# Second-layer scores over three banks, issued one tile further ahead, in the two draining steps

### What does this kernel compute?

```
x = x + topk32_attention(layernorm(x), ctx)      # layer 0
x = x + moe_top2_of_8(layernorm(x)) + shared     # layer 0
x = x + rope_attention(layernorm(x), ctx)        # layer 1: softmax(Q K / 4) V, then W_o
x = x + fp6_quantised_linear(layernorm(x))       # layer 1
```

### What does the change do?

In a step without `att0` the scores of `att1` went in turn to `S1` and `S0[0]`, those of tile t at tick 2t. Now they go in turn to `S1`, `S0[0]` and `S0[1]`: tiles 0 and 1 at tick 0, and after that tile k/2 + 1 at each even tick k. The wait for the exponential that frees the bank is for three tiles back instead of two. Everything else keeps its place.

```diff
         def s1_bank(st, t):
-            return S1 if st.batch(0) or t % 2 == 0 else S0[0]
+            return S1 if st.batch(0) else (S1, *S0)[t % 3]
...
                 else:
-                    wait(pe, e1_ready, b.n(NT, max(t - 1, 0)))
+                    wait(pe, e1_ready, b.n(NT, max(t - 2, 0)))
                     if t == 1 and st.batch(1):
                         pe.wait_ge(e0_ready, NT * BATCH)
                 scores(s1_bank(st, t), QB1, K1, t).then_inc(s1_full, 1)
...
                     if att1 and k % 2 == 0 and not att0:
-                        if k // 2 < NT:
-                            scores1(st, k // 2)
+                        for t in ((0, 1) if k == 0 else (k // 2 + 1,)):
+                            if t < NT:
+                                scores1(st, t)
                         if k >= 4:
                             weighted1(st, k // 2 - 2)
```

### What did one profiled run look like?

How to read it: one execution, slowest core, us unless ns; L and a number is a source line. 1 busy time by engine, 2 the same in 40 slices (tenths; PEclk the granted TensorE clock), 3 DMA queues, 4 the chain that set the end, 5 groups by cost and what they waited for, 6 DMA issues and landing times.

```text
span 1267.4 us, 28595 instructions
## 1 busy us (share of the span) xinstructions
PE 1037.8 (82%) x8388; PEld 710.9 (56%) x8388; DVE 1047.1 (83%) x3249; ACT 754.1 (60%) x1690; POOL 681.2 (54%) x1032
## 2 busy tenths in 40 slices
PE   4567879797987989799888989889797988978874
PEld 2335556565655656465565656556564656655542
DVE  3887888998989898799889899889988998998333
ACT  1554557475755757476665757566574755656542
POOL 2634544465655746465563657456473746656541
PEclk9687999999999999999999999999998998989997
DMA  6400000001000000100000010000001000000000
GB/s 193 149 13 27 16 26 19 16 13 35 14 21 28 19 16 15 34 14 20 28 22 15 16 33 13 21 28 20 18 17 31 13 23 25 8 24 9 13 8 6
DMA packets 25873, 34.21 MB, mean 27 GB/s; under 512 B 3394, under 2 KB 23146, under 8 KB 25706
## 3 DMA queue, kind: packets, MB, share of 16 engines
q1 hardware_dynamic: 25706, 32.18, 8.3%
HBM read 22.97 MB, written 1.64 MB: 19 GB/s over the span
## 4 chain that ended last, share of the span: by engine, by line
PE 63%; DVE 12%; issue 10%; ACT 8%; POOL 5%; DMA 1%; SPq 0%; DVEq 0%; ACTq 0%; POOLq 0%; another core or an unknown queue 0%
PE PA L442 15%; PE PB L442 12%; PE TB L479 8%; PE S L442 8%; PE S0a L442 6%; PE C L442 6%; PE S0b L442 5%; DVE V L1127 5%; DVE R L1148 3%; ACT XE L852 1%; ACT PT L761 1%; PE PA L503 1%; DVE XN L959 1%; ACT E L923 1%; POOL QB L1201 1%
## 5 line engine op out<-in xcount | busy, mean ns | idle before, releaser
L1148 DVE MATCH_REPLACE8 R<-V,R 128x361 f32<-128x361 f32 (+1 forms) x624 | 318.7, 517 | 0.0
L1127 DVE MAX8 V<-R 128x8 f32<-128x361 f32 (+1 forms) x624 | 300.4, 518 | 2.5
L1215 POOL TENSOR_TENSOR WT<-E,ER 128x361 f32<-128x361 f32 (+1 forms) x208 | 198.2, 954 | 123.4 <-ACT ER L783 92.1
L761 ACT ACTIVATE PT<-TB 128x384 f32<-128x384 f32 (+1 forms) x416 | 198.6, 477 | 92.9 <-PE TB L479 92.2
L1227 POOL TENSOR_SCALAR nb<-V 128x1 f32<-128x1 f32 (+1 forms) x208 | 38.6, 192 | 276.2 <-DVE V L1127 264.6
L442 PE MATMUL S<-K,QB 128*128 128x361 f32 (+1 forms) x424 | 167.9, 484 | 13.2 <-POOL K L1257 6.8
L1057 DVE TENSOR_REDUCE nb<-S 128x1 f32<-128x361 f32 (+1 forms) x196 | 101.5, 518 | 62.6 <-PE S L442 62.5
L783 ACT ACTIVATE ER<-R,nb 128x361 f32<-128x361 f32 (+1 forms) x208 | 122.7, 594 | 15.5 <-issue 13.8
L923 ACT ACTIVATE E<-S,nb 128x361 f32<-128x361 f32 (+1 forms) x196 | 110.4, 563 | 35.2 <-DVE nb L1057 33.7
L479 PE MATMUL TB<-ident_sb,E 128*128 128x128 f32 (+1 forms) x624 | 106.1, 279 | 26.7 <-ACT E L923 24.8
L479 PE MATMUL TB<-ident_sb,WT 128*128 128x128 f32 (+1 forms) x624 | 105.8, 280 | 22.9 <-POOL WT L1215 22.3
(11 more groups left out here) (165 smaller groups left out, 2124.2 us busy)
## 6 DMA issues: line engine op xcount, KB each, us to landing
ctxT<-in_ctxT SPq DMA_DIRECT2D x32, 361.0 KB, 3.5
KS<-KP SPq DMA_DIRECT2D x32, 180.5 KB, 2.1
PT<-in_w_up SPq DMA_DIRECT2D x4, 704.0 KB, 5.7
PT<-in_w_down SPq DMA_DIRECT2D x8, 256.0 KB, 3.6
Xin<-in_x SPq DMA_DIRECT2D x16, 100.0 KB
QR<-QR SPq DMA_DIRECT2D x32, 50.0 KB, 1.9
out<-X SPq DMA_DIRECT2D x16, 100.0 KB
PT<-in_w_down SPq DMA_DIRECT2D x8, 96.0 KB, 3.8
```

Source lines behind the costliest of these rows:

```text
L761: last = nc.scalar.activation(dst, src, func if bias is None else ACT.Identity, **({} if bias is None else {"bias": bias}))
L1127: ins = nc.vector.max(out=V8[0:n, q, r, :], in_=src)
L1148: ins = nc.vector.match_replace(out=r_of(t)[0:n, :], in_to_replace=V8[0:n, q, r, :], in_values=src, imm_value=GONE)
L1215: nc.gpsimd.tensor_tensor(WT[q][0:n, 0:KEYS], E[q][0:n, :], ER[q][0:n, :], ALU.subtract).then_inc(w0_ready, 1)
```

### What were the times without the change?

| what | value |
| --- | --- |
| median time | 1275.74 us |
| profiled execution, its time and span | 1269.18 us, 1267.4 us |
| busy: VectorE, TensorE, ScalarE, GpSimd | 1047.1, 1037.8, 754.1, 681.2 us |
| 1170 to 1217 us (first draining step): TensorE, ScalarE, VectorE busy | 38.69, 25.58, 15.64 us |
| 1217 to 1247 us (second draining step): the same | 22.18, 13.54, 10.24 us |
| granted clock of TensorE in these two stretches | 1.00 and 0.94 |

### What happened to the run time?

Change in run time: +0.56%.

The changed kernel took 1281.16 us (median of 20 runs, 1270.36 to 1299.35) against 1275.49 us for the kernel before (20 runs, 1265.06 to 1292.49): a ratio of 1.0056 with a 95% interval of 1.0029 to 1.0083, slower by some 7 us with 4 to 11 in the interval. Both kernels scatter over more than 25 us from run to run, and the ratios leave out the disturbed runs.

The account below looks back on a forecast made before the run. The prediction took a TensorE-ScalarE ring, not the scores, to set the pace in the draining steps. From 0.6 + 0.6 + 0.4 - 0.2 it summed about 1.4 us more, so 1277 us, range 1273 to 1284.

Parts of the forecast that it names:

- There is no wait for scores to take away: Both draining steps: ScalarE stood idle for a maximum only once, 3.8 us at the first tile.
- The ring: Last draining step: TensorE transposes, ScalarE copies out, then takes the next exponential; sets the 1.60 us pace, without the scores.
- The gain of at most 0.2 us: Both draining steps: the most that issuing scores earlier could save.
- A second tile's scores at the start of a step delay what hangs on it, 0.6 us in each step: Tick 0 of both draining steps: extra scores precede turning back the sums and the first transposes; 0.6 us each in the sum.
- the row read beforehand: Timeline of the second draining step before the change: the chain went through the displaced work at tick 0, 1.08 us.
- The seam tile beside a weighted sum costs 0.4 us: Seam tile's four matmuls (1.22 us for 0.61) meet a weighted sum; ring slack some 0.15 us, so about 0.4 us lost.
- The strongest way to slower: Both draining steps: displacement paid at each of 13 tiles, 16 us, time 1292 us; chance 0.04 for slower by over 1%.

### Why was the prediction right in its range and short in its sum?

The forecast was 1277 us with a range of 1273 to 1284 and 0.93 on a change within 1%. The median of 1281.16 us lies in the range and the ratio of 1.0056 within 1%. The sum behind it, 1.4 us, was too small for the some 7 us of that ratio: the range held the result by its width.

**The main cause of the loss is the order of matmuls on TensorE in the last two steps of the pipeline that have a second-layer attention (the draining steps), together with a lower granted clock.** Issuing the scores one tile ahead puts matmuls in front of urgent ones in two places of each step: at the start of the step, where two tiles' scores stand instead of one's, and at the seam tile (four score matmuls instead of two), which now meets a weighted sum. These add 0.49 + 0.60 us in the first step and 0.78 + 0.47 us in the second, 2.34 us, in the first trace of the changed kernel. Its two draining steps are 3.23 us longer than before, in a second trace 6.0 us (51.42 + 30.80 against 49.58 + 26.63); the rest over the displaced work goes with the clock. With the three banks alone, each tile's scores at their old tick, the steps take 49.58 and 26.62 us, as before, and the ratio is 0.9979 (0.9945 to 1.0013).

The clock and the times of all runs say the same of the whole kernel. In the runs that the ratios compare and whose clock is on record, the mean granted clock was 0.930 in the changed kernel and 0.926 where the scores run ahead from tile 5 on, both with the seam tile moved. It was 0.934 in the kernel before, and 0.935 both with the banks alone and with the lead given back before the seam. A straight line through these 112 runs, time against clock, gives an estimate: the changed kernel is 2.1 us slower at equal clock (1.2 to 3.0), about the price of the order, and 0.01 of the clock is worth some 10 us, so the other 4 of the 6 us between the means of these runs go with the clock. The slowdown shows where the seam tile is moved (ratios 1.0056, 1.0034 and 1.0054), and not where it keeps its old tick (0.9979 and 0.9994).

- *There is no wait for scores to take away: right.* The ring of transposing a tile, copying it out, taking the next exponential and transposing that kept its period of 1.60 us. The maxima now lie 2.62 us ahead of their exponential instead of 0.85 us, and nothing starts sooner. The gain of at most 0.2 us did not come: the stretch between the transposes of tiles 1 and 2 of the second step, where the chain has one more late maximum, is 1.81 us before and after. VectorE takes this maximum only behind its norm of the sums, at 1226.52 us before and at 1238.07 us after, though the changed kernel has the scores ready at 1234.77 us: its own order holds it, not the scores.
- *A second tile's scores at the start of a step delay what hangs on it, 0.6 us in each step: right, with sizes of 0.49 us in the first step and 0.78 us in the second.* For the second step the row read beforehand had 1.08 us, and the sum took 0.6. There the matmuls at the start ran at half clock: the first two took 1.54 us after a wait of 3.79 us, where in the kernel before they took 0.85 us after one of 2.89 us. The delay was 2.01 us in the second trace of the change, where the half clock lasted longer, 1.01 us with the change in the second step alone, and 0.70 us with the lead given back before the seam.
- *The seam tile beside a weighted sum costs 0.4 us: the term of the sum that was mis-sized.* It was counted once, from the ring of the second step, though both steps have a seam. It measured 0.47 us there and 0.60 us in the first step, 1.07 us in all. With the lead given back before the seam both are gone. With the scores ahead only from tile 5 on both are there in the same size, while the first step's start is as before. TensorE takes matmuls strictly in turn; the Trainium skill says so too, in "TensorE: Matmul & The Clock Gate", section "Step-by-step: what each phase is for", where only weight loads are pulled ahead of running matmuls. The trace agrees: the transposes start at 1199.96 us, right behind the four seam matmuls from 1198.08 and the weighted sum from 1199.32.
- *No term for the clock: the step that was missing.* In the first draining step the granted clock was 1.00 in four traces with the old order there and 0.96 in both of the change. It was 0.97 with the lead given back before the seam and 0.93 with the scores ahead from tile 5 on. With the half clock the changed kernel lost 0.74 to 0.79 us more between the seam and the DMA that swaps the queries (1.88 - 1.09 and 1.83 - 1.09 us); ten matmuls of the mixture of experts took 0.99 us there instead of 0.61. In the second step the clock was 0.95 in one trace of the change and 0.83 in the other. For the same 179 matmuls TensorE was busy 2.90 us longer in the latter, and the step was 2.83 us longer.
- *The strongest way to slower, a displacement paid at all 13 tiles of both steps (16 us): it did not happen.* Between the transposes of tiles 1 and 3 there are 3.41 us with and without the lead; besides the two places only the last, short tile pays, 0.10 us in the second step.
- *The 12.0 us between the two profiled spans are no measure of the change.* 8.9 us lie ahead of the draining steps, where the instructions are the same. That part took 1170.54, 1176.95 and 1180.17 us in three traces with the old order, and 1179.42 and 1170.76 us in the two of the change, so the scatter is as large within a kernel as between the two.

What stays open is the last part of the size. The traces give 3.1 and 6.5 us for everything from the first displaced matmul to the end; the comparisons give 4 to 11 us in the first and 0 to 9 us in the second, at 95%. They overlap, so no further cause is needed, but two traces do not tell how often the second step runs at 0.83, and they do not exclude that the part ahead differs by a few us. That the displacement brings the half clock into the first step rests on its coming in all four traces with displaced scores there (in one only at the step's end) and in none of four with the old order. Why the clock is lower where the seam tile is moved is not shown; it was not tried by moving the clock itself.

### What carries over to other kernels?

Before issuing work further ahead, look for the wait that it would shorten: if the consumer is held by its own engine's order, a longer lead is worth nothing, and the pulled-forward instructions are paid by whatever they now precede. Shift a schedule by one slot and check each slot for what now meets in it, such as a tile of double size and an extra sum, once for every step in which it happens. When a small change moves a profiled span, split the span at the first changed instruction before explaining anything.

### What did the runs show of the hardware?

Identical instructions took 1170.54 to 1180.17 us ahead of the draining steps, and TensorE's clock goes with the time: by the line through 112 runs, an estimate, 0.01 of the mean granted clock goes with some 10 us of the whole. Two steps of the loop with the same 532 matmuls, the first from the trace of the changed kernel and the second from that of the kernel before, in the columns of the stages above:

```profile
428.51:502.94 74.43, 65.41 (x532) 45.66 (x524) 65.47 (x203) 46.04 (x105) 41.98 (x64) 0.93 0.07 20
```

```profile
580.22:651.60 71.38, 62.41 (x532) 43.20 (x524) 64.38 (x203) 46.04 (x105) 42.02 (x64) 0.98 0.07 21
```

With the clock at 0.93 the step is 3.05 us longer and TensorE is busy for 3.00 us more. The Trainium skill says that the number of slow matmuls at a kernel's start varies from run to run, as the gate's watching is not tied to that start ("TensorE: Matmul & The Clock Gate", section "What's actually happening"). The traces agree in that the same code got another clock in another run: the second draining step of the changed kernel ran at 0.95 in one trace and at 0.83 in the other. Where the clock does not differ, a step repeats to 0.01 us: the first draining step took 49.57 or 49.58 us in four traces. A second surprise was the DMA that swaps neighbouring partitions of the queries, from SBUF to SBUF, on the path that starts the second draining step: it took 1.90 us in seven traces and 3.15 us in the eighth, and that step began 1.25 us later for it.
